# A retention and mixture-of-experts layer: the orders of four engines and all PSUM banks laid out anew, the last state update dropped

## The diff under test

No operation is altered. The order of steps changes on GpSimd, ScalarE, VectorE and TensorE, nearly all banks in `PLACE` change, and the `after` lines change with them. `state_add(3, 1)` and `state(3, 1)`, the update of the state behind the last chunk, are left out; no step reads that state. Of the parts of the diff, the beginning and the end of TensorE's list are shown, the steps around scores and attention in between, and what belongs to them on VectorE.

```diff
 PLACE = {
-    ("state_add", 2, 0): "U0", ("state_add", 2, 1): "U0", ("state_add", 3, 0): "U1", ("state_add", 3, 1): "M",
+    ("state_add", 2, 0): "U1", ("state_add", 2, 1): "M", ("state_add", 3, 0): "Y", ("up_proj", 0, 0): "Y",
...
         @block.vector
             low_w(2)
+            stats1(0, 1)
+            low_w(1)
             rotary(0, 0)
-            stats1(0, 1)
+            stats1(1, 0)
             rotate(0, 0)
-            low_w(1)
+            stats1(1, 1)
             rotary(0, 1)
...
+            gating(2, 7)
+            gating(2, 8)
             route_a(3)
             rank(3)
-            gating(2, 7)
-            gating(2, 8)
             route_b(3)
-            result(0)
-            result(1)
             mix(3, 0)
-            state(3, 1)
             mix(3, 1)
             mix(3, 2)
             mix(3, 3)
             mix(3, 4)
             mix(3, 5)
             mix(3, 6)
+            result(1)
             mix(3, 7)
             result(2)
             final(3)
...
         @block.tensor
             centre(0)
             centre(2)
+            pe.wait_ge(w_full.sem, 1)
+            centre(1)
             proj_qk(0, 0)
-            centre(1)
             proj_g(0, 0)
             proj_qk(0, 1)
-            after(rparts, 0, 0)
+            proj_v(0, 0)
+            proj_v(0, 1)
+            after(sg, 0, 0)
             proj_g(0, 1)
+            after(v_sb, 0, 0)
             qk_t(0, 0)
-            proj_v(0, 0)
-            after(sg, 0, 0)
-            proj_v(0, 1)
...
             scores(0, 0)
-            after(sg, 0, 1)
-            proj_qk(1, 0)
+            qk_t(0, 1)
...
             attend(1, 1)
-            after(xl2, 0, 0)
+            after(rparts, 3, 0)
             out_t(1, 0)
...
             scores(2, 0)
+            after(qkt, 3, 0)
+            x2_t(0, 0)
+            x2_t(0, 1)
+            proj_qk(3, 1)
...
             attend(2, 0)
+            after(xl2, 0, 1)
+            out_t(1, 1)
             after(sg, 3, 1)
+            router(0)
...
             attend(2, 1)
             after(hid, 0, 7)
+            qk_t(3, 1)
             x2_t(1, 1)
...
-            router(3)
-            after(hid, 2, 6)
-            up_proj(2, 7)
-            up_proj(2, 8)
             down_proj(2, 6)
-            y_t(0)
             after(hid, 2, 8)
             up_proj(3, 0)
+            up_proj(3, 1)
+            router(3)
             down_proj(2, 7)
-            y_t(1)
-            after(hid, 3, 0)
-            up_proj(3, 1)
             down_proj(2, 8)
-            after(hid, 3, 1)
+            after(route_a_step, 3)
             down_last(3, 0)
-            after(outs, 0)
-            state_add(3, 1)
-            after(outs, 1)
+            down_last(3, 1)
+            up_proj(3, 2)
+            up_proj(3, 3)
+            up_proj(3, 4)
+            down_last(3, 2)
+            pe.wait_ge(mixed.sem, TILES * 1)
+            up_proj(3, 5)
+            after(hid, 3, 4)
+            down_last(3, 3)
+            pe.wait_ge(mixed.sem, TILES * 2)
+            up_proj(3, 6)
+            pe.wait_ge(mixed.sem, TILES * 3)
+            down_last(3, 4)
+            down_last(3, 5)
+            pe.wait_ge(mixed.sem, TILES * 4)
+            down_last(3, 6)
+            pe.wait_ge(mixed.sem, TILES * 5)
             comb_t(3)
-            up_proj(3, 2)
-            down_last(3, 1)
-            after(st, 3, 1)
-            up_proj(3, 3)
-            down_last(3, 2)
-            pe.wait_ge(mixed.sem, TILES * 2)
-            up_proj(3, 4)
-            down_last(3, 3)
...
             up_proj(3, 7)
-            down_last(3, 6)
             pe.wait_ge(mixed.sem, TILES * 6)
             up_proj(3, 8)
+            y_t(1)
+            pe.wait_ge(mixed.sem, TILES * 7)
             down_last(3, 7)
-            pe.wait_ge(mixed.sem, TILES * 7)
+            after(hid, 3, 8)
             bias(3, 0)
-            after(hid, 3, 8)
+            after(outs, 1)
             bias(3, 1)
             y_t(2)
             down_last(3, 8)
```

More of the change, by code:

```diff
@@ L458, in _ @@
             rstd1(0)
+            low_x(1)
             square_eps(0, 0)
-            low_x(1)
             rstd1(1)
@@ L463, in _ @@
             low_x(2)
+            rstd1(2)
             fold_norm()
             low_x(3)
-            rstd1(2)
             low_experts()
             rstd1(3)
-            square_eps(1, 0)
             rms(0, 0)
@@ L472, in _ @@
             low_x(4)
+            square_eps(1, 0)
+            rms(0, 1)
+            square_eps(1, 1)
+            normalize_out(0, 1)
             rstd1(4)
-            square_eps(1, 1)
-            rms(0, 1)
-            normalize_out(0, 1)
             rstd2(0, 0)
-            square_eps(2, 0)
             rms(1, 0)
             normalize_out(1, 0)
+            square_eps(2, 0)
             rstd2(0, 1)
@@ L489, in _ @@
             rstd2(1, 1)
+            rstd2(2, 0)
             rms(2, 1)
@@ L492, in _ @@
             normalize_out(2, 1)
-            rstd2(2, 0)
+            rstd2(2, 1)
             rms(3, 0)
             normalize_out(3, 0)
-            rstd2(2, 1)
-            rstd2(3, 0)
             rms(3, 1)
             normalize_out(3, 1)
+            rstd2(3, 0)
             rstd2(3, 1)
@@ L621, in _ @@
             gates(0, 0)
+            values(0, 0)
+            values(0, 1)
+            gates(0, 1)
             qk_sb(0, 0)
-            gates(0, 1)
-            values(0, 0)
             x1_hi(3)
-            values(0, 1)
+            values(1, 0)
+            values(1, 1)
             split_experts()
             qk_sb(0, 1)
[L629 to L632, removed]
             gates(1, 0)
             gates(1, 1)
+            split_biases()
+            squares(0, 0)
+            qk_sb(1, 0)
+            x1_hi(4)
+            gates(2, 0)
             values(2, 0)
-            qk_sb(1, 0)
-            gates(2, 0)
-            x1_hi(4)
+            qk_sb(1, 1)
             squares(0, 1)
@@ L641, in _ @@
             values(2, 1)
-            qk_sb(1, 1)
             qk_sb(2, 0)
@@ L645, in _ @@
             squares(1, 0)
+            transposed_out(0, 1)
+            gates(3, 0)
+            qk_sb(2, 1)
             values(3, 0)
[L647 to L650, removed]
             squares(1, 1)
             transposed_out(1, 0)
-            gates(3, 1)
             values(3, 1)
             qk_sb(3, 0)
+            x2_hi(0, 0)
             x2_hi(0, 1)
+            gates(3, 1)
             squares(2, 0)
-            qk_sb(3, 1)
+            transposed_out(1, 1)
+            x2_hi(1, 0)
             exps(0)
@@ L662, in _ @@
             hidden(0, 2)
-            transposed_out(1, 1)
             hidden(0, 3)
+            transposed_out(2, 0)
             hidden(0, 4)
-            x2_hi(1, 0)
             hidden(0, 5)
-            transposed_out(2, 0)
             comb_rows(0)
+            comb_sb(0)
             hidden(0, 6)
-            comb_sb(0)
             hidden(0, 7)
             squares(2, 1)
+            qk_sb(3, 1)
+            x2_norm(2, 0)
             x2_hi(1, 1)
             hidden(0, 8)
+            x2_hi(2, 0)
             hidden(1, 0)
-            hidden(1, 1)
+            exps(1)
             squares(3, 0)
             transposed_out(2, 1)
+            hidden(1, 1)
             hidden(1, 2)
[L681 to L686, removed]
             comb_rows(1)
             comb_sb(1)
+            hidden(1, 3)
             x2_norm(2, 1)
+            hidden(1, 4)
             hidden(1, 5)
+            squares(3, 1)
+            x2_hi(2, 1)
             hidden(1, 6)
-            x2_hi(2, 1)
             hidden(1, 7)
+            sums(0)
             hidden(1, 8)
+            exps(2)
+            hidden(2, 0)
+            transposed_out(3, 0)
+            comb_sb(2)
+            comb_rows(2)
+            transposed_out(3, 1)
+            sums(1)
             x2_norm(3, 0)
[L696 to L699, removed]
+            hidden(2, 1)
+            hidden(2, 2)
+            hidden(2, 3)
             x2_hi(3, 0)
[L701 to L706, removed]
             hidden(2, 4)
-            hidden(2, 5)
             x2_norm(3, 1)
             x2_hi(3, 1)
+            hidden(2, 5)
             hidden(2, 6)
-            exps(3)
             hidden(2, 7)
             hidden(2, 8)
-            sums(1)
             hidden(3, 0)
             hidden(3, 1)
-            sums(2)
-            comb_sb(3)
+            exps(3)
             hidden(3, 2)
@@ L724, in _ @@
             hidden(3, 6)
+            comb_sb(3)
             hidden(3, 7)
             hidden(3, 8)
+            sums(2)
             store_last(1)
@@ L958, in _ @@
             low_w(2)
+            stats1(0, 1)
+            low_w(1)
             rotary(0, 0)
-            stats1(0, 1)
+            stats1(1, 0)
             rotate(0, 0)
-            low_w(1)
+            stats1(1, 1)
             rotary(0, 1)
-            stats1(1, 0)
+            rotary(1, 0)
             rotate(0, 1)
-            stats1(1, 1)
+            rotate(1, 0)
```

(344 more changed lines are left out.)

12 lines of the change are left out of this document (5 added, 7 removed), and 50 rows, old and new, of the table PLACE.

## The program it belongs to

```python
def attn(x, Wq, Wk, Wv, Wg, Wo, g_norm_w):        # 4 heads, 32 wide for q and k, 64 for v
    q, k = rotary(x @ Wq.T, x @ Wk.T);  v = x @ Wv.T;  g = x @ Wg.T
    scores = einsum('bhtd,bhsd->bhts', q * 32 ** -0.5, k) * decay_mask    # gamma_h ** (t - s) for t >= s
    o = einsum('bhts,bhsd->bhtd', scores, v)
    o = o * rsqrt(mean(o * o, -1) + EPS) * g_norm_w * silu(g)
    return o @ Wo.T

def ffn(x, ...):
    shared = silu(x @ sh_up_w + sh_up_b) @ sh_down_w + sh_down_b
    comb = top 2 of softmax(x @ gate_w.T), normalized to sum 1
    ye = silu(einsum('nd,edh->neh', x, up_w) + up_b) @ down_w + down_b
    return einsum('ned,ne->nd', ye, comb) + shared

x = x + attn(layernorm(x), ...)
x = x + ffn(layernorm(x), ...)
```

## Baseline

| | |
|---|---|
| median of 3 runs | 132.98 us (132.47 to 133.07) |
| profiled execution, own time | 132.56 us |
| profiled execution, span | 130.8 us |
| TensorE matmul busy | 125.0 us (96%), 1341 instructions |
| VectorE busy | 103.8 us (79%), 314 instructions |
| ScalarE busy | 68.8 us (53%) |
| GpSimd busy | 51.6 us (39%) |
| TensorE's granted clock | full in all slices |
| chain that ended last | TensorE 82%, VectorE 7%, DMA 4%, ScalarE 2% |

### Its profile

One profiled execution on the slowest core, in us unless ns is written; L12 is line 12 of the kernel. 1 busy time (PEld: TensorE's weight loads), 2 busy tenths in 40 slices (PEclk: granted clock), 3 DMA queues, 4 the chain that ended last, 5 costly groups with the idle time before them and its releaser, 6 DMA issues.

```text
span 130.8 us, 3553 instructions
## 1 busy us (share of the span) xinstructions
PE 125.0 (96%) x1341; PEld 99.0 (76%) x1341; DVE 103.8 (79%) x314; ACT 68.8 (53%) x136; POOL 51.6 (39%) x78
## 2 busy tenths in 40 slices
PE   5999999999999999899999999999999999999990
PEld 5788998988999987588875776666566577799980
DVE  2499999999998989966999886898619379757781
ACT  3448799481627359384393587224435344454420
POOL 6649999915952095521964203005304000000000
PEclk9999999999999999999999999999999999999999
DMA  3999980000000000006930029600198000320005
GB/s 100 320 357 366 343 327 15 5 3 5 8 0 0 5 0 5 0 5 219 292 143 0 0 70 321 261 0 0 25 301 321 0 8 0 103 60 0 0 5 160
DMA packets 9893, 13.58 MB, mean 104 GB/s; under 512 B 1378, under 2 KB 7036, under 8 KB 9876
## 3 DMA queue, kind: packets, MB, share of 16 engines
q1 hardware_dynamic: 9172, 12.82, 29.8%
q10 hardware_dynamic: 704, 0.52, 1.2%
HBM read 12.25 MB, written 1.10 MB: 102 GB/s over the span
## 4 chain that ended last, share of the span: by engine, by line
PE 82%; DVE 7%; DMA 4%; ACT 2%; issue 1%; SPq 1%; DVEq 0%
PE bU L1287 12%; PE bA L1194 7%; PE bM L1287 5%; PE bA L1263 4%; DMA ROT<-rotary_tables 4%; PE bU L1109 4%; PE bA L1162 4%; PE bU L1110 3%; PE bU L1111 3%; PE bU L1213 3%; PE bA L1109 2%; PE bA L1111 2%; PE bA L1110 2%; PE bA L1188 2%; PE bY L1109 2%; PE bY L1110 2%
## 5 line engine op out<-in xcount | busy, mean ns | idle before, releaser
L423 POOL TENSOR_TENSOR RR<-SS,NHALF 128x8 f32<-128x8 f32 x8 | 13.2, 1652 | 19.7 <-DVE SS L795 19.7
L907 DVE TENSOR_TENSOR HG<-CB,HB 128x512 f32<-128x512 f32 x24 | 16.8, 739 | 0.8 <-ACT HB L568 0.6
L1287 PE MATMUL bU<-HG,DW 128*128 128x512 f32 x32 | 15.2, 592 | 0.0
L568 ACT ACTIVATE HB<-bA,UB 128x512 f32<-128x512 f32 x13 | 8.9, 686 | 8.4 <-PE bA L1111 8.1
L543 ACT ACTIVATE SQ<-bA 128x512 f32<-128x512 f32 x8 | 4.8, 600 | 11.4 <-PE bA L1194 11.3
L775 DVE TENSOR_TENSOR SC<-bA,MASK 128x512 f32<-128x512 f32 x16 | 10.2, 679 | 0.6 <-PE bA L1162 0.4
L437 POOL TENSOR_SCALAR VE<-MV 128x2 f32<-128x2 f32 x8 | 2.9, 365 | 18.2 <-DVE MV L820 18.2
L568 ACT ACTIVATE HB<-bU,UB 128x512 f32<-128x512 f32 x12 | 8.1, 683 | 3.1 <-PE bU L1111 2.7
L1287 PEld LDWEIGHTS bU<-HG,DW 128*128 128x128 f32 x32 | 6.0, 189 | 4.5 <-issue 3.1
L1194 PE MATMUL bA<-V,SC 128*64 128x64 f32 x256 | 9.2, 225 | 0.0
L430 POOL TENSOR_TENSOR OG<-OGR,RR 128x512 f32<-128x512 f32 x8 | 8.9, 1107 | 0.5
(11 more groups left out here) (229 smaller groups left out, 359.8 us busy)
## 6 DMA issues: line engine op xcount, KB each, us to landing
CB<-scratch SPq DMA_DIRECT2D x12, 512.0 KB, 5.5
ROT<-rotary_tables SPq DMA_DIRECT2D x8, 256.0 KB, 5.0
X<-x SPq DMA_DIRECT2D x8, 128.0 KB, 5.2
out<-OUT SPq DMA_DIRECT2D x7, 128.0 KB, 1.9
CB<-xt SPq DMA_DIRECT2D x3, 256.0 KB, 5.2
UW<-upw SPq DMA_DIRECT2D x1, 576.0 KB, 5.7
DW<-dnw SPq DMA_DIRECT2D x1, 576.0 KB, 4.8
W<-wqkvg ACTq DMA_DIRECT2D x3, 128.0 KB, 3.2
```

The source lines that it names most:

```text
L423: pool.tensor_tensor(RR[:, n], SS[:, n], NHALF[:, 0:2 * H], ALU.pow).then_inc(rr.sem, 1)
L568: act.activation(HB[:, k, :], place("up_proj", g, k), ACT.Silu, bias=UB[:, e:e + 1]).then_inc(hid.sem, 1)
L907: dve.tensor_tensor(HG[:, k % RING, :], CB[:, k - 1, :], HB[:, k, :], ALU.mult).then_inc(gated.sem, 1)
L1287: pe.matmul(place("down_proj", g), DW[:, e * P:(e + 1) * P], HB[:, 0, :] if k == 0 else HG[:, k % RING, :], start=(k == 0), stop=(k == E)) ...
```

## A guess before measuring

TensorE, busy without a gap, was taken as the bound. Terms of -0.5, -0.6 and +0.4 us gave -0.7, and about 0.2 us of small gains made 132.1 us, with 8 chances in 10 between 130.8 and 133.4.

## On the chip

About level: a run takes 0.42% less time than it did.

| | before | after |
|---|---|---|
| median | 132.81 us (132.37 to 133.34, 20 runs) | 132.19 us (131.53 to 133.25, 20 runs) |
| ratio after/before | | 0.9958, 95% interval 0.9941 to 0.9974 |
| profiled execution, own time / span | 132.56 / 130.8 us | 132.46 / 129.9 us |
| TensorE busy | 125.0 us, 1341 instructions | 123.3 us, 1325 instructions |
| first attention step starts | 15.34 us | 18.11 us |

The changed kernel is faster by 0.42%, or 0.56 us, with an interval of 0.35 to 0.78 us. The forecast was 0.9 us less than the median known then (132.98 us), as a change, and 132.1 us as a time. Medians and ranges here are of all runs; ratios and their intervals leave out the few runs, called slow, that lie over 1.5% above the fastest of their kernel.

What follows compares the result with a forecast made beforehand.

Steps and rivals of the forecast that it cites:

- the 0.5% that the forecast gave the larger chance to be passed (0.52): Whole kernel: faster by over 0.5% at chance 0.52, within 0.5% at 0.31, slower by over 0.5% at 0.17.
- 0.36 us for the matmuls and 0.15 us for the slower transposes behind them: Last state update, on TensorE: dropping 16 matmuls and the slower switch into four transposes saves 0.5 us.
- Some eight such places make 0.6 us: TensorE's full-size steps behind head-tiled matmuls: the new order saves 0.05 to 0.1 us at each of some eight, 0.6 us.
- The start I take as even: Start of the kernel: the new order is taken to cost or gain nothing there.
- the 0.2 us allowed for small gains there and for fewer waits: Start and waits: about 0.2 us allowed as a further gain in the sum.
- its way to end slower: Nearly full early VectorE: one later rotation or score mask makes TensorE wait twice for about 1 us, giving 134.0 us.
- The wait for the second result's store, 0.4 us: End: the final sum reuses the second result's output buffer, so its store lands about 0.4 us too late, adding that.
- Mixes that keep up though the router comes later: VectorE's mixes, about 1.0 us for each expert, otherwise keep up despite the later router.

## Looking back

### Why the forecast's time was right, and which of its steps were not

The prediction was 132.1 us, a gain of 0.9 us, and 132.19 us was measured, a gain of 0.56 us (0.35 to 0.78). The direction was right and the time inside the range. That it came within 0.1 us is in part luck: the kernel before came out at 132.81 us and not at the 132.98 us that the forecast counted from, and terms that were wrong or missing cancelled in part. The gain of 0.42% also stays below the 0.5% that the forecast gave the larger chance to be passed (0.52).

**The main cause of the gain is the dropped state update.** Left out of the kernel before, and nothing else changed, it takes 132.85 to 132.15 us: 0.65 us (0.3 to 1.0), as much as the whole change. The forecast took 0.36 us for the matmuls and 0.15 us for the slower transposes behind them, and TensorE's stretch from first attention step to last matmul became 0.50 us shorter. This step was right. Without the state update, the old orders and banks stand at a ratio of 0.9951 and the new ones at 0.9958 (0.9941 to 0.9974), so between them no difference is resolved.

**The new orders and banks by themselves gained nothing that was measured.** Putting the state update back into the changed kernel gave 133.98 us, above the kernel before, though part of that was a late load and a slow store in that kernel's profile. Yet they do shorten TensorE's sequence: of the 1.76 us by which it is shorter behind the first attention step, 0.50 to 0.55 is the state update, and about 1.2 is the order.

- *"Some eight such places make 0.6 us"*, for full-size steps behind head-tiled matmuls (those of scores, attention and state, which use 32 or 64 rows or columns): right in kind, somewhat too large in size. The transposes behind attention steps do cost 0.58 or 0.59 us in place of 0.44, in the changed kernel too, a projection's first matmul behind a state update 0.32 in place of 0.12, and an up projection's behind a router 0.34 in place of 0.23. The Trainium skill's page "TensorEngine Tiling (Array Packing)", section "Key Properties", says that a change of tiling mode drains TensorE; the rows behind head-tiled matmuls agree with a price of 0.15 to 0.2 us. But there are hardly fewer such places: behind the first attention step 16 full-size steps stand behind head-tiled ones before and 15 after, the one less being that of the dropped update, and those that pay 0.1 us behind a router went from four to two. Added up from the rows of both traces, this is worth about 0.4 us, an estimate. Much of the order's 1.2 us was elsewhere: between 47.24 and 55.19 us TensorE of the kernel before took 7.95 us for steps that come to 7.3 us by their usual rows, 0.3 us of it a recorded wait behind VectorE's routing. The new order has no wait there. The rest isn't put down to single rows here.

These rows of the kernel before, from the chain, end that stretch: VectorE finishes the routing, does the sum for the residual (`X`, L809), and TensorE's transposes (L1204) come behind it.

```profile
54.61 0.19 DVE CX L896
54.80 0.35 DVE X L809
55.15 0.04 issue
55.19 0.66 PE bU L1204 x4
```

- *"The start I take as even"*: this step failed, and with it the 0.2 us allowed for small gains there and for fewer waits, of which only the wait just named came. In the profile the first attention step comes 2.77 us later for 2.10 us of work done ahead of it, so 0.67 us are lost. In two other profiles in which the start was not touched (the changed kernel with a third buffer, and with the state update back) it started at 18.47 and 18.91 us, so 1.03 and 1.47 us were lost. The forecast had named a late rotation or mask as its way to end slower, with two waits of about 1 us; it is one wait of 0.58 us, for the mask.

What was overlooked is VectorE's queue. It now does a statistics step and the low part of a weight block ahead of the first rotation, so the first rotary product starts at 8.13 us in place of 7.25; it does the third chunk's rotary product and rotation ahead of the first mask; and its rotations run beside GpSimd's subtractions, which hold them up: 2.37 us for two that take 1.28 when GpSimd is held. The statistics step waits for a load of `x`, whose landing differs from run to run. In four profiles (the changed kernel, and that with a third buffer, with a weight block's centring put back behind the first projection, and with the state update back) it started at 7.14, 7.49, 7.57 and 7.93 us, and the first attention step came at 18.11, 18.47, 18.55 and 18.91 us: each time 10.97 or 10.98 us later, with no recorded wait of VectorE between. TensorE's own wait for the weight block, 0.2 to 1.6 us in six profiles with this start, set the time of that step in none of the four.

These rows of the chain lead into the start, in the kernel before and then in the changed kernel: what VectorE waited for, and its first step behind it.

```profile
2.21 4.94 DMA ROT<-rotary_tables
...
7.25 0.69 DVE RA L757
```

```profile
2.68 4.44 DMA X<-x
...
7.14 0.50 DVE ST L742 x2
```

- *The wait for the second result's store, 0.4 us*: the wait was there, 0.43 us. As a term of the sum it was too large, since the last group's store has to be issued behind the third result's as well: from last matmul to end the kernel takes 0.19 us longer, and taking the wait away by a third buffer gave back 0.16 us. In one run with the state update back it was 1.88 us.
- *Mixes that keep up though the router comes later*: right. TensorE has no gap from 18.11 us to its last matmul.
- *A term that the forecast didn't have*: time outside the recorded span. In 61 runs of the kernel before it is 1.68 to 1.77 us, in the 20 runs of the changed kernel 1.69 to 3.00, with a median of 2.01, so about 0.3 us of the gain is lost where no row shows it. With that centring put back, with or without GpSimd held until the rotations are done, it is 1.68 to 1.78 in all 16 runs; but with the state update put back, and the centring where the change has it, it is 1.69 to 1.86. The cause stays open.

So in the profiles the sum is -1.76 us for the state update and the order, +0.67 to +1.47 for the start and +0.19 for the end, which is -0.90 to -0.10 us of span. With +0.67 for the start and 0.3 us outside the span it comes to -0.6 us, beside 0.56 us measured by the ratio. So what the order saves on TensorE goes into the start, the end and the time outside the span. No single repair of the start brought it back. With GpSimd's subtraction held until the rotations are done, the wait for the mask went, but the next pair of such instructions met further on, and 0.69 us were lost there (132.46 us). With the weight block's centring put back, TensorE waited for the first rotation in place of the block, and for the mask as before (132.07 us, not resolved from 132.19). Both together gave 131.95 us, with a ratio of 0.9932 (0.9906 to 0.9957), which does not stand apart from the changed kernel either. The statistics step was not moved back in any run. How much of the 1.2 us could be had stays open.

### What to carry to other kernels

Where one engine is busy without a gap, work that nobody reads is the surest gain: here the last state update was worth its rows, 0.5 us, and dropping it alone was worth the whole change. A denser sequence on that engine pays only if the engines that feed its first steps deliver as early as before; price the start by the feeder's queue, including loads that stand ahead in it. A step swapped on VectorE can meet another instruction of GpSimd, and then costs as much as is left of that one (2.3 us here): look at both queues side by side before a swap.

### What was not expected of the hardware

Swapping two neighbouring VectorE steps, to cure a wait of 0.58 us, made the kernel about 2.2 us slower: a rotation with two SBUF inputs, 0.58 us by itself, took 2.86 us beside a GpSimd subtraction of 2.65 us, and 3.14 us in another run with the same swap. The blocking goes both ways: GpSimd's subtraction of 512 columns took 1.83 us where a rotation on VectorE began within 0.02 us of it, and 1.28 to 1.30 us otherwise. VectorE's mask, which reads one input from PSUM and one from SBUF, showed no such stretch: it took 1.28 us beside the same 2.65 us subtraction in the changed kernel, and 1.25 to 1.29 us in the other rows of the start.
